# Earlier first maxima in full attention, reordered stack copies, and reordered first steps of the sorted experts, in a two-layer transformer kernel on eight cores

**Profiler page.** One profiled execution on the slowest core, in us unless ns is written; L12 is line 12 of the kernel. 1 busy time (PEld: TensorE's weight loads), 2 busy tenths in 40 slices (PEclk: granted clock), 3 DMA queues, 4 the chain that ended last, 5 costly groups with the idle time before them and its releaser, 6 DMA issues.

```text
span 1211.0 us, 25342 instructions; the slowest of 8 cores (1172.8 to 1211.0 us)
## 1 busy us (share of the span) xinstructions
PE 930.6 (77%) x9861; PEld 592.0 (49%) x9861; DVE 762.0 (63%) x1538; ACT 566.2 (47%) x880; POOL 283.5 (23%) x480
## 2 busy tenths in 40 slices
PE   3368978797998999964895489999967946963868
PEld 3367974343444454453794112223257923640458
DVE  3744536878777877556544788888266465555834
ACT  2134464365554555632443067777833412431763
POOL 2344561586410100213144000000002311101100
PEclk9688988798999999975897579999967987975979
DMA  7311130221111110140002311110040024103113
GB/s 210 102 32 29 37 96 10 38 30 22 28 19 28 24 22 15 38 122 22 15 27 79 40 17 27 16 16 2 1 139 19 19 78 124 39 2 102 37 53 109
DMA packets 61783, 57.06 MB, mean 47 GB/s; under 512 B 11009, under 2 KB 45922, under 8 KB 61666
## 3 DMA queue, kind: packets, MB, share of 16 engines
q1 hardware_dynamic: 56354, 44.74, 16.1%
q0 software_dynamic: 3584, 7.35, 2.0%
q10 hardware_dynamic: 1728, 3.34, 0.9%
HBM read 33.38 MB, written 11.21 MB: 37 GB/s over the span
## 4 chain that ended last, share of the span: by engine, by line
PE 43%; DVE 27%; issue 13%; ACT 5%; SPq 5%; DMA 4%; another core or an unknown queue 1%; DVEq 1%; POOL 0%; ACTq 0%; POOLq 0%
DVE negmax L2733 15%; PE pO L1730 8%; PE banks L1695 5%; PE banks L1673 5%; PE banks L1380 3%; PE pO L1396 3%; PE pO L1744 2%; SPq L759 2%; PE banks L1653 2%; DMA QS<-max_rows 2%; PE pO L1533 1%; PE banks L1590 1%; PE banks L1520 1%; DVE XN L2208 1%
## 5 line engine op out<-in xcount | busy, mean ns | idle before, releaser
L2733 DVE TENSOR_REDUCE negmax<-banks 128x2 f32<-128x1024 f32 (+4 forms) x384 | 397.1, 1064 | 118.9 <-PE banks L1673 64.6
L2099 ACT ACTIVATE XN<-banks 128x1024 f32<-128x1024 f32 x160 | 163.5, 1027 | 91.8 <-PE banks L1653 55.6
L1673 PE MATMUL banks<-KS,QS 48*128 48x512 bf16 x704 | 135.3, 394 | 54.5 <-DVE negmax L2733 26.2
L1695 PE MATMUL banks<-QS,KS 51*128 51x512 bf16 (+3 forms) x768 | 122.9, 351 | 30.5 <-DVE negmax L2733 21.4
L2018 ACT ACTIVATE hidden<-banks,prod 128x256 f32<-128x256 f32 x196 | 80.5, 476 | 119.8 <-PE banks L1380 81.1
L1673 PEld LDWEIGHTS banks<-KS,QS 48*128 48x128 bf16 x704 | 33.7, 95 | 166.6 <-issue 104.6
L1380 PE MATMUL banks<-XSS,W1S 128*128 x436 | 93.4, 316 | 27.9 <-DVE W1S L2604 15.1
L2099 ACT ACTIVATE PT<-banks 128x1024 f32<-128x1024 f32 x80 | 82.0, 1026 | 50.0 <-PE banks L1653 30.1
L2099 ACT ACTIVATE PT_more<-banks 128x1024 f32<-128x1024 f32 x80 | 82.1, 1026 | 48.3 <-PE banks L1653 29.2
L1730 PE MATMUL pO<-XN,VJ 128*32 128x256 f32 (+1 forms) x1472 | 102.9, 359 | 0.4 <-ACT XN L2099 0.3
L1396 PE MATMUL pO<-W_all,hidden 128*128 x784 | 100.8, 283 | 2.4 <-issue 1.9
(11 more groups left out here) (326 smaller groups left out, 1531.3 us busy)
## 6 DMA issues: line engine op xcount, KB each, us to landing
W_all<-in_L_ffn_W_dram SPq DMA_DIRECT2D x48, 256.0 KB, 5.8
WR<-in_L_ffn_W_dram SPq DMA_DIRECT2D x16, 256.0 KB, 3.2
YB<-sorted_dram SPq DMA_DIRECT2D x14, 256.0 KB, 4.1
k_stack_dram<-Kp ACTq DMA_DIRECT2D x12, 272.0 KB, 4.7
KS<-k_stack_dram SPq DMA_DIRECT2D x28, 102.0 KB
KS<-Kp SPq DMA_DIRECT2D x52, 51.0 KB
QS<-Qp SPq DMA_DIRECT2D x50, 48.0 KB
token_dram<-XN SPq DMA_DIRECT2D x8, 256.0 KB, 4.6
```

The costliest lines, as they stand in the source:

```text
L1673: ins = pe.matmul(o[:, 0:w], Q[:, t * P:(t + 1) * P], K[:, WIN + at:WIN + at + w], start=True, stop=not last, skip_group_check=True)
L1695: ins = pe.matmul(o[:, x:x + count * P], K[:, WIN + kt * P:WIN + (kt + 1) * P], Q[:, q * P:(q + count) * P], start=(x == 0), stop=not caus ...
L2099: act.activation(PT[at % PT_RING], pair.rearrange("p h f -> p (h f)"), ACT.Exp, scale=SCALE).then_inc(exp_done, 1)
L2733: dve.tensor_reduce(dst, src, AX_X, ALU.max, negate=True).then_inc(a_free, 1)
```

**Starting point.**

| engine | busy us | share of the span |
|---|---|---|
| TensorE matmul | 930.6 | 77% |
| VectorE | 762.0 | 63% |
| ScalarE | 566.2 | 47% |
| GpSimd | 283.5 | 23% |

**Task.**

```python
x = L0_attn_x                                            # (2, 1024, 128)
x = x + 0.5 * _L0_ffn_ref(_layernorm(x), ...)            # 8 experts, two per token, with a capacity
x = x + _L0_attn_ref(_layernorm(x), ...)                 # causal attention and a decaying memory
x = x + 0.5 * _L0_ffn_ref(_layernorm(x), ...)
x = x + 0.5 * _L1_ffn_ref(_layernorm(x), ...)            # holds an attention over the full sequence, see below
x = x + _L1_attn_ref(_layernorm(x), ...)                 # window of 32 tokens to either side
x = x + 0.5 * _L1_ffn_ref(_layernorm(x), ...)

def _L0_ffn_ref(x, Wg, W1, b1, W2, b2):
    logits = xt @ Wg; gates = softmax(logits)
    # idx1, idx2: largest and second largest; pos1, pos2: rank of the token within its expert; C = capacity
    xe = xe.at[idx1, pos1].add(xt * keep1).at[idx2, pos2].add(xt * keep2)
    h = gelu(einsum('ecd,edf->ecf', xe, W1) + b1)
    ye = einsum('ecf,efd->ecd', h, W2) + b2
    return ye[idx1, pos1] * (w1 * keep1) + ye[idx2, pos2] * (w2 * keep2)

def _L1_ffn_ref(x, ...):
    q, k, v = split(_ln(x, ln1_g, ln1_b) @ Wqkv + bqkv, 3)
    attn = softmax(einsum('bqhd,bkhd->bhqk', q, k) / sqrt(dh))
    x = x + einsum('bhqk,bkhd->bqhd', attn, v) @ Wo + bo
    xt = _ln(x, ln2_g, ln2_b)
    # one of 8 experts per token, and a dense residual network rW1, rW2 for all; mixed by coef
    ff = moe_out * coef[:, 0:1] + rm * coef[:, 1:2]
    return x + ff
```

**Patch.** Four things are changed.

1. In the full stage the first job's maxima are split in two halves. The rows of the first half of the query tiles go into the stack, the scores of those tiles begin, and the second half's maxima and the next job's are taken while they run, faster than before until 2.3 jobs are reached. The first job's chunks are ordered so that the first half of the query tiles comes first.
2. The first job's K copies: in the full, window and quarter stages the second head's three go to ScalarE's queue, and in window and quarter those left on SyncE come before the store of the Q stack.
3. In the sorted stages the row numbers (`take_ids`) come before the table of pairs, and the second pair's matrix is split before the first tokens are taken.
4. In the third sorted stage SyncE stores the tokens before it loads experts 2 to 7.

```diff
+FIRST_DONE = (0.8, 2.3)
 class Mode:
+        self.halved = kind == "full"
+    def chunks_of(self, j):
+        return self.chunks[0::2] + self.chunks[1::2] if self.halved and j == 0 else self.chunks
+    def split_of(self, j, x):
+        return j + (self.halved and (j > 0 or x == 2))
+    def split_tiles(self, x):
+        half = self.TQ // 2
+        return {0: (0, self.TQ), 1: (0, half), 2: (half, self.TQ)}[x]
+    def max_time(self, done):
+        if self.halved and done < FIRST_DONE[1]:
+            return (done - FIRST_DONE[0]) / (FIRST_DONE[1] - FIRST_DONE[0])
+        return done - 1 - self.lead
...
         for j in range(self.jobs):
-            start = j - 1 - self.lead
             for u in range(self.U):
-                put(start + float(spent[u] + spent[u + 1]) / 2 / float(spent[-1]), 1, "max", j, u)
-            put(start + 1, 1, "split", j, 0)
-            put(j - self.rows_lead, 0, "rows", j, 0)
+                put(self.max_time(j + float(spent[u] + spent[u + 1]) / 2 / float(spent[-1])), 1, "max", j, u)
+            if self.halved and j == 0:
+                put(self.max_time(0.5), 1, "split", 0, 1)
+                put(self.max_time(0.62), 0, "rows", 0, 1)
+                put(self.max_time(1.0), 1, "split", 0, 2)
+                put(self.max_time(1.12), 0, "rows", 0, 2)
+            else:
+                put(self.max_time(j + 1), 1, "split", j, 0)
+                put(min(j - self.rows_lead, self.max_time(j + 1.12)) if j == 1 and self.halved else j - self.rows_lead, 0, "rows", j, 0)
...
# SyncE, attention stacks
                 copy(sp, mode, 0, 0)
+                sp.wait_ge(parts_ready, n.parts + 2)
+                copy(sp, mode, 0, 1, range(1 if mode.kind != "causal" else 2))
+                n.loads[0] += 2 * 2 * len(GROUP_ROWS)
                 if mode.stored_from < mode.jobs:
                     store(sp, mode, 0)
-                sp.wait_ge(parts_ready, n.parts + 2)
-                copy(sp, mode, 0, 1)
-                n.loads[0] += 2 * 2 * len(GROUP_ROWS)
-                if mode.stored_from < mode.jobs:
                     n.stored += 2 * 6 * 16
                     sp.wait_ge(stack_stored, n.stored)
...
# SyncE, third sorted stage
                     sp.wait_ge(o_free, n.o + 2)
+                    store_tokens(SORTED_FULL, len(quads(arg.out_tiles)))
                     load_experts(1, 2, EXPERTS)
-                    by_expert(SORTED_FULL, len(quads(arg.out_tiles)))
+                    by_expert(SORTED_FULL)
...
# ScalarE
             def key_stacks(mode):
+                if mode.kind != "causal":
+                    act.wait_ge(parts_ready, n.parts + 2)
+                    copy(act, mode, 0, 1, [1])
                 if mode.stored_from < mode.jobs:
-                    act.wait_ge(parts_ready, n.parts + 2)
                     store(act, mode, 1)
...
# VectorE, sorted stages
                     take_ids(st)
+                    pair_table(st)                 # the nine operations that stood at the end of places(st)
...
                 pair_biases(st)
+                pairs.append(pair_weights(st, 1, base))
                 take_tokens(st, 0)
+                take_tokens(st, 1)
                 pair_masks(st)
                 dve.wait_ge(y_zeroed, n.pairs)
-                take_tokens(st, 1)
...
                 for p in range(st.pairs):
-                    if p + 1 < st.pairs:
+                    if 0 < p and p + 1 < st.pairs:
                         pairs.append(pair_weights(st, p + 1, base + p))
```

More of the change, by code:

```diff
@@ L746, in build, with copy @@
         projection_items = []
-        def copy(queue, mode, j, which):
+        def copy(queue, mode, j, which, heads=range(2)):
             k = j % BUFFERS
             parts, groups, _, dst, _, src, w = held(mode, which, j)
-            for hh in range(2):
+            for hh in heads:
                 at = (2 * j + hh) % HEADS * DH
@@ L893, in stacks @@
                     if what == "rows":
-                        n.rows[j % 2] += 2
-                        sp.wait_ge(rows_ready, n.a + j + 1)
-                        rows = PARTS * mode.TQ
+                        m, (first, stop) = mode.split_of(j, x), mode.split_tiles(x)
+                        n.rows[m % 2] += 2
+                        sp.wait_ge(rows_ready, n.a + m + 1)
+                        rows = PARTS * (stop - first)
                         for hh in range(2):
                             at = STACK * hh + ROWS
-                            sp.dma_start(QS[j % BUFFERS][at:at + PARTS, 0:mode.QW].rearrange("m (t q) -> m t q", q=P),
-                                         max_rows[j % 2][rows * hh:rows * (hh + 1), :]).then_inc(rows_in[j % 2], 16)
-                        if j == 0:
+                            sp.dma_start(QS[j % BUFFERS][at:at + PARTS, first * P:stop * P].rearrange("m (t q) -> m t q", q=P),
+                                         max_rows[m % 2][rows * hh:rows * (hh + 1), :]).then_inc(rows_in[m % 2], 16)
+                        if j == 0 and x < 2:
                             fill(BUFFERS - 1)
@@ L911, in stacks @@
                 n.g += mode.H * mode.jobs
-                n.a += mode.jobs
+                n.a += mode.jobs + mode.halved
                 n.o += mode.jobs
@@ L935, in load_residual, with store_tokens @@
                 n.w[0] += 2
-            def by_expert(st, normed):
-                v = pair_views(st)
+            def store_tokens(st, normed):
                 for m in range(normed):
@@ L946, in by_expert @@
                         sp.dma_start(token_rows_of(quad), tiles_of(XN, quad)).then_inc(tokens_stored, 16)
+            def by_expert(st):
+                v = pair_views(st)
                 if st.tiles is ALL:
@@ L965, in _ @@
                 if kind == "moe" and arg is ALL:
-                    by_expert(SORTED_ALL, len(quads(ALL)))
+                    store_tokens(SORTED_ALL, len(quads(ALL)))
+                    by_expert(SORTED_ALL)
                 elif kind == "moe":
@@ L973, in _ @@
                     load_experts(0, 2, EXPERTS)
-                    by_expert(SORTED_OWN, len(quads(ALL)))
+                    store_tokens(SORTED_OWN, len(quads(ALL)))
+                    by_expert(SORTED_OWN)
                 elif arg is FULL:
@@ L1133, in attention @@
                 copy_v(mode, 1, 1)
-                tq = mode.TQ
-                for what, j, _ in mode.schedule():
+                for what, j, x in mode.schedule():
                     if what == "lines":
@@ L1144, in attention @@
                     elif what == "split":
-                        pool.wait_ge(negmax_ready, n.splits + j + 1)
+                        pool.wait_ge(negmax_ready, n.splits + mode.split_of(j, x) + 1)
+                        first, stop = mode.split_tiles(x)
+                        tq = stop - first
                         by_head = negparts[:, 0:2 * PARTS * tq].rearrange("p (h m t) -> p h m t", h=2, m=PARTS)
@@ L1156, in attention @@
                         copy_v(mode, j + 2, j % 2)
-                n.splits += mode.jobs
+                n.splits += mode.jobs + mode.halved
                 n.o += mode.jobs
@@ L1678, in max_part, with score_part @@
                 return ins
-            def score_part(mode, k, c, pair):
+            def score_part(mode, k, j, c, pair):
                 heads = stacked(k, ROWS + PARTS, pair)
@@ L1692, in score_part @@
                 causal = mode.kind == "causal"
-                for kt, q, count, x in mode.chunks[c]:
+                for kt, q, count, x in mode.chunks_of(j)[c]:
                     for Q, K, o in heads:
@@ L1716, in value_part @@
                 products = [[] for _ in range(4)]
-                for kt, q0, count, x in mode.chunks[c]:
+                for kt, q0, count, x in mode.chunks_of(j)[c]:
                     for hh in range(2):
@@ L1757, in attention @@
                         at = n.g + H * j + x
-                        if x == 0:
-                            n.rows[j % 2] += 2
-                            pe.wait_ge(rows_in[j % 2], 16 * n.rows[j % 2])
+                        if x == 0 or (mode.halved and j == 0 and x == H // 2):
+                            part = mode.split_of(j, 0 if j or not mode.halved else (2 if x else 1)) % 2
+                            n.rows[part] += 2
+                            pe.wait_ge(rows_in[part], 16 * n.rows[part])
                         m, pair = slot_bank()
-                        score_part(mode, k, x, pair).then_inc(st_ready, 1)
+                        score_part(mode, k, j, x, pair).then_inc(st_ready, 1)
                         emptied[m] = exp_done, at + 1
@@ L1790, in attention @@
                     elif what == "rows":
-                        pe.wait_ge(negparts_ready, n.splits + j + 1)
+                        split, (first, stop) = n.splits + mode.split_of(j, x), mode.split_tiles(x)
+                        pe.wait_ge(negparts_ready, split + 1)
                         m, pair = slot_bank()
```

(20 more changed lines are left out.)

**Forecast.** No single engine was taken to bound the kernel where the change acts; serial chains at stage openings leave engines idle. Terms 9 + 2 + 0.5 + 4 + 1.5 = 17 us, taken as 14 us: 1203 us, range 1195 to 1212 us.

**After the run.** Change in run time: -0.64%.

The kernel with the change takes 1206.33 us (median of 20 runs) against 1214.97 us for the kernel before (20 runs). The ratio is 0.9936, with a 95% interval of 0.9915 to 0.9958: about 7.8 us faster. The profiled execution has a span of 1202.9 us, now on core 1 of the first die, where it was 1211.0 us on core 5 of the second. In every profile one die takes longer than the other in the first two sorted stages; it is called the held-up die here (cores 4 to 7 in the profile before, cores 0 to 3 in the profile after).

What follows compares the result with a forecast made beforehand.

Steps and rivals of the forecast that it cites:

- Third sorted stage, forecast 5 us: Third sorted stage: earlier row numbers, no 1.0 us token-store wait, second pair's products up to 4 us sooner; 5 us put on it.
- First two sorted stages, forecast 2 us each from the row numbers: First two sorted stages: the table holds up the gather, so moving it behind the row numbers gives about 2 us each.
- Copies at the opening of the full stage, forecast 2 us: Full stage opening: one queue issues the last K copies; three of them on another take 2 us off.
- Halved maxima, forecast to be given back but for 0.5 us: Full stage: scores start some 9 us sooner, but VectorE is already busy 16.98 of 20 us, so 0.5 us stays.
- a loss of 10 us from TensorE and VectorE waiting for each other over the score banks: Full stage, first job, within the strongest opposing case: 24 maxima against 16 score steps cost 10 us; total time 1221 us.
- Window and quarter, forecast 1.5 and 4 us: Window and quarter stages: K copies ahead of the Q store and on two queues leave 1.5 and 4 us.
- the step on the second job's loads: Window and quarter stages: the second job still waits for stored stacks, whose loads move up by only 1 to 3 us.

**Why the forecast held within its range and missed one large term.**

**Main cause.** The kernel became 7.8 us faster (ratio 0.9936) because the openings of the sorted stages and of two attention stages became shorter, the third sorted stage above all: 86.5 us before, 80.9 after. The sorted part of the change alone gave 0.9927, as much as everything together, because the halved maxima lengthened the full stage by 5.2 us and ate what the copies won. That part alone took 5.2 us off the shorter die (median core, 1180.7 to 1175.5 us), about the third stage's gain, and 9.6 us off the longer one (1207.2 to 1197.6 us), which sets the time. The longer die is held up in the first two sorted stages (125.2 and 82.6 us in the kernel after, against 110.6 and 75.0 us on the other), and the further 4.4 us fit there. The time of 1206.33 us lay inside the range of 1195 to 1212 us; the forecast gain was 14 us, the measured one 8. The forecast started from three runs at 1217.11 us, and the 20 runs of the kernel before gave 1214.97, so 2 us of the nearness to 1203 us are luck.

**Third sorted stage, forecast 5 us: right, 5.6.** Splitting the second pair's matrix and taking the second tokens early was the term that paid: with these two put back the stage from the place comparison on took 63.1 us, as before, instead of 59.3. No run told the two apart. The token store ahead of the weight loads took away VectorE's wait of 1.03 us. Moving the row numbers ahead of the table brought the gather 1.2 us forward and, with the second split late, nothing at the end of the stage; no run had the early split without it.

**First two sorted stages, forecast 2 us each from the row numbers: the step failed.** In the first two stages the gather came 0.6 and 1.5 us sooner, but the first product of the first pair came 1.4 us later in the first stage, and 0.2 us sooner in the second, since the table and the second matrix now stand in front of it. On the die that is not held up the stages took 110.6 us (before 109.7) and 75.0 (before 75.8). With the second matrix and tokens put back, so that the row numbers worked alone, it was 110.0 and 74.9 us: nothing in the first stage and 0.9 us in the second. The held-up die did win 3.2 and 2.1 us between the profiles (128.4 to 125.2, 84.7 to 82.6), so the forecast's 4 us came about in size, but by another way, and that is luck. The step took the gather for the limit of the stage. The chain of waits of the kernel before, core 1, first sorted stage, shows otherwise:

```profile
51.68 2.50 DMA OT<-token_dram,prod
...
57.88 0.44 DVE W1S L2602
...
59.30 2.94 PE banks L1380 x12
...
63.75 0.30 DVE s L2286
...
69.65 0.44 DVE W1S L2602
...
71.07 2.92 PE banks L1380 x12
```

The gather is on it once. Then VectorE's second matrix, TensorE, VectorE's mixing weights (from L2286 on) and VectorE's third matrix follow each other, and after that TensorE is busy for 10.00 us of 10. On the held-up die the first stage took 125.2 to 128.5 us in four profiles with the second matrix split early and 128.4 to 129.5 us in three without it, so about 2 us came from that. Why only this die gains from it is not shown.

**Copies at the opening of the full stage, forecast 2 us: nearly right, 1.5.** From the first copy to the first maximum it is 9.8 us, before 11.3. Nine issues on SyncE take 6.6 us where twelve took 8.7. The Trainium skill, "DMA: Bandwidth & Descriptors", section "Issuing engines are not separate DMA queues", says that DMAs of all issuing engines end up on the same 16 DMA engines, and that a second issuer saves only the issuing time. The trace agrees: 3 issues of 0.70 us would be 2.1 us, and 1.5 of them were won.

**Halved maxima, forecast to be given back but for 0.5 us: the largest miss, a loss of 5.2 us.** The bound was seen rightly, the cost was not. The forecast read the bound from a stretch (16.98 of 20 us) that lies mostly in the second job; on core 1 VectorE was busy for 43.0 of the 46.2 us up to the second job's first exponential, so there were only 3.2 us to win, however soon the scores start. What was overlooked is the queue in front of the rows. SyncE issues in order; the rows of the first half were ready at 682.28 us and left at 685.14, behind copies that nobody needed yet, while VectorE and TensorE ran dry. With the third job's copies moved behind the rows the first exponential came another 2.9 us sooner (14.4 instead of 17.3 us behind the first maximum), and first to last maximum fell from 182.2 to 177.9 us, the same as with the halving taken out (177.9) and 0.9 above before (177.0). The forecast had named a loss of 10 us from TensorE and VectorE waiting for each other over the score banks; with the copies out of the way no loss was left against the kernel without the halving. The Trainium skill, "DMA: Bandwidth & Descriptors", section "Anatomy of one DMA — SWDGE (gpsimd) path", says that a wait for a semaphore is made by the issuing sequencer ahead of the dispatch, while the DMA engines just consume their queues. The trace has the delay in that same place, on the sequencer, though the DMA is SyncE's and what it waited for was not a semaphore but the issues ahead of it: 2.9 us on SyncE, and 1.80 us for the DMA once issued.

**The clock adds to it.** In the kernel after, core 0 ran at full clock from 24 to 30 us behind the first maximum, core 1 still at 0.50, and their third jobs started at 72.4 and 74.6 us. Later the clock fell on both, to 0.72 on core 0 and 0.71 on core 1 (713.20 to 719.20), after TensorE had been busy for only 4 to 5 us of 6 beside maxima at one and a half times the old pace; in the same place before it was 1.00. With the third job's copies moved, two cores had 0.50 from 42 to 48 us behind the first maximum and started their third job at 72.0 us, where core 1 had 0.82 and started at 69.5. The 2.2 us between cores 0 and 1 of the kernel after are the size of this part, as far as the traces show it; no run set the clock alone.

**Window and quarter, forecast 1.5 and 4 us: too large, 0 and 2.1, and the step on the second job's loads failed.** The first maximum came 10.7 us sooner in the window stage and 8.1 us in the quarter stage. But the second job waits for stacks that come back from DRAM. SyncE's timeline of the kernel after, window stage (start us, us; x6 is six issues):

```profile
979.98 4.37 SPq L788 DMA_DIRECT2D QS<-Qp  x6
984.39 2.10 SPq L788 DMA_DIRECT2D KS<-Kp  x3
986.54 8.04 SPq L794 DMA_DIRECT2D q_stack_dram<-Qp  x6
998.95 0.34 SPq L891 DMA_DIRECT2D QS<-q_stack_dram  x1
```

The first reload starts 19.0 us behind the first copy. Before, it was 17.6 us (988.36 to 1006.00 on core 5): there the K copies were issued while the store landed, and that wait was free. Now the store's landing, 5.8 us from its last issue, stands alone. The forecast had seen that the second job waits for these loads, but had them come 1 to 3 us sooner; they came 1.3 us later in the window stage and 0.6 us later in the quarter stage (15.9 us behind the first copy, before 15.3). In the quarter stage 2.1 us are left over, since before the first job's maxima took 4.7 us behind the last K copy ahead of the second job's, and now they run while SyncE still stores.

**What to carry to other kernels.**

Before work is started earlier, ask what the engine that bounds the stretch has left: VectorE was busy for 43.0 of 46.2 us, so starting the scores up to 9.3 us sooner could give 3 us at most. Then look at the queue through which the early result must pass: an in-order queue filled with copies that are needed later turned an earlier start that was worth nothing into a loss of 4 to 5 us, and moving 12 copies behind 2 small ones mended it. When a copy is taken out of the shadow of a store, the store's landing becomes a wait by itself; follow the second job as well as the first.

**What was not expected of the hardware.**

One die is held up in the first two sorted stages and the other is not. In two profiles of the kernel before it was cores 4 to 7 (128.4 and 129.5 us in the first stage, against 109.7 and 111.6), in the kernel after and in its four variants cores 0 to 3 (125.2 to 129.2 us, against 110.0 to 110.7; the variants are the kernel without the halving, with the late third copies, with the sorted part alone, and with the late second matrix). ScalarE waits there up to 6.80 us for something without a name. In the second stage it is 84.7 against 75.8 us before and 82.6 against 75.0 after. The slowest core gives the time, so 28 us of it lay there before (18.7 and 8.9) and 22 us after (14.6 and 7.6), more than this whole change moved.

The side is not the kernel's. On the chip on which the four variants ran, cores 0 to 3 were the longer die in all 20 runs of the kernel before too (median core 1207.2 against 1180.7 us); on another chip the same kernel had cores 4 to 7 longer. So the side differed between two chips with one kernel; what decides it stays open. A gain on the held-up die is safest read against the same die of the same chip.

The issuing of a DMA is not of one length: six stores to DRAM on SyncE took 8.04 us in the window stage (1.3 us each) while ScalarE issued six of its own in 8.21 us, and 5.39 us in the quarter stage (0.9 us each), against 0.70 us for a copy from SBUF to SBUF.
